# Edge part of a graph kernel: one of four scalings moved to ScalarE, products put behind the sums, two loops unrolled by four

## What was changed

ScalarE scales the last pair (slots 6 and 7) in 32 activations with a scale per partition. The loops of ScalarE and TensorE run over four units with constant buffer numbers; the number of units is rounded up to a multiple of four, which 116 is. TensorE makes all four products of unit u+3 after the sums of unit u, with the two turns of u+4 between them. VectorE scales three units ahead and three pairs only, the ring of scaled units has four places instead of three, and the number of units of the next tile is read inside `finish`.

```diff
-RING = 3
+RING = 4
...
                     wait(s_nbr_free, i * SETS + b + 1)
+                    wait(s_pair1_act, i * SETS + b + 1)
...
             def product(unit, k, seen):
 
                 pe.wait_ge(s_tTc, seen * 2 + k // 2 + 2)
-                pe.wait_ge(s_wfree, seen * 4 + k + 1)
+                if k % 2 == 0:
+                    pe.wait_ge(s_pair0_free, seen * 2 + k // 2 + 1)
+                elif k == 1:
+                    pe.wait_ge(s_pair1_act, seen + SETS)
+                else:
+                    pe.wait_ge(s_pair1_dve, seen + 1)
                 pe.sem_inc(s_settled_pe, 1)
                 for j in range(2):
                     lo = (2 * k + j) * P
-                    mm = pe.matmul(pw[:, 2 * (k % 2) + j, :], one(termsT[:, bass.ds(unit, 1), lo:lo + P]), wk[:],
-                                   start=True, stop=True)
-                mm.then_inc(s_w, 1)
+                    mm = pe.matmul(pw[:, 2 * (k % 2) + j, :], termsT[:, unit, lo:lo + P], wk[:], start=True, stop=True)
+                mm.then_inc(s_w_act if k == 3 else s_w, 1)
...
-            for u in range(2):
+            for half in range(2):
+                turn(0, half, 0)
+            for u in range(3):
                 for half in range(2):
-                    turn(u, half, u)
-            for k in range(4):
-                product(0, k, 0)
-            for half in range(2):
-                turn(0, half, 2)
-            for k in range(4):
-                product(1, k, 1)
-            for half in range(2):
-                turn(1, half, 3)
-            for k in range(2):
-                product(0, k, 2)
-            total = pe.value_load(levels[0:1, NT:NT + 1], min_val=1, max_val=MANY)
-            pe.reg_mov(step, 0)
-            with pe.Fori(0, total) as _s:
-                u = pe.snap(step, min_val=0, max_val=MANY)
-                even = pe.snap(u % 2, min_val=0, max_val=1)
-                odd = pe.snap((u + 1) % 2, min_val=0, max_val=1)
-                sums(pe.snap(u % RING, min_val=0, max_val=RING - 1), u)
-                for k in range(2, 4):
-                    product(even, k, u + 2)
-                turn(even, 0, u + LEAD)
-                product(odd, 0, u + 3)
-                turn(even, 1, u + LEAD)
-                product(odd, 1, u + 3)
-                pe.reg_add(step, step, 1)
+                    turn((u + 1) % 2, half, u + 1)
+                for k in range(4):
+                    product(u % 2, k, u)
+            quads = pe.value_load(levels[0:1, NT + 2:NT + 3], min_val=1, max_val=MANY)
+            with pe.Fori(0, quads) as i:
+                for b in range(SETS):
+                    u = i * SETS + b
+                    sums(b % RING, u)
+                    product((b + 3) % 2, 0, u + 3)
+                    product((b + 3) % 2, 1, u + 3)
+                    turn(b % 2, 0, u + LEAD)
+                    product((b + 3) % 2, 2, u + 3)
+                    turn(b % 2, 1, u + LEAD)
+                    product((b + 3) % 2, 3, u + 3)
...
-                here = attention(ring)
+                here = eo[:, ring, :].rearrange("p (c m o) -> p c m o", m=2, o=FEAT)[:, :, 0, :]
                 act.activation(here, here, ACT.Exp).then_inc(s_ex, 1)
+
+            def last_pair(ring, held, seen):
+
+                act.wait_ge(s_nbr_ok, seen + 1)
+                act.wait_ge(s_w_act, seen + 1)
+                act.sem_inc(s_settled_act, 1)
+                wide = 2 * FEAT
+                for j in range(SLOT - 2, SLOT):
+                    for c in range(FEAT):
+                        lo = j * 2 * CH + c * wide
+                        done = act.activation(eo[:, ring, lo:lo + wide], pw[:, j - 4, c * wide:(c + 1) * wide], ACT.Copy,
+                                              scale=nbr[:, held, j * FEAT + c:j * FEAT + c + 1])
+                done.then_inc(s_pair1_act, 1)
...
+            for u in range(2):
+                high(u, u + 2, u + 2)
+                middle(u, u + 2)
+                last_pair(u, u, u)
+                for half in range(2):
+                    turned(u, half, u + 2)
             fading(0, 0)
             powers(0, 0)
-            for half in range(2):
-                turned(0, half, 2)
-            high(1, 3, 3)
-            middle(1, 3)
-            for half in range(2):
-                turned(1, half, 3)
-            total = act.value_load(levels[0:1, NT:NT + 1], min_val=1, max_val=MANY)
-            act.reg_mov(step, 0)
-            with act.Fori(0, total) as _s:
-                u = act.snap(step, min_val=0, max_val=MANY)
-                even = act.snap(u % 2, min_val=0, max_val=1)
-                odd = act.snap((u + 1) % 2, min_val=0, max_val=1)
-                high(even, act.snap(u % SETS, min_val=0, max_val=SETS - 1), u + LEAD)
-                fading(odd, u + 1)
-                middle(even, u + LEAD)
-                powers(act.snap((u + 1) % RING, min_val=0, max_val=RING - 1), u + 1)
-                for half in range(2):
-                    turned(even, half, u + LEAD)
-                act.reg_add(step, step, 1)
+            quads = act.value_load(levels[0:1, NT + 2:NT + 3], min_val=1, max_val=MANY)
+            with act.Fori(0, quads) as i:
+                for b in range(SETS):
+                    u = i * SETS + b
+                    high(b % 2, b, u + LEAD)
+                    last_pair((b + 2) % RING, (b + 2) % SETS, u + 2)
+                    fading((b + 1) % 2, u + 1)
+                    middle(b % 2, u + LEAD)
+                    powers((b + 1) % RING, u + 1)
+                    for half in range(2):
+                        turned(b % 2, half, u + LEAD)
...
             def scaled(ring, held, seen):
 
                 dve.wait_ge(s_nbr_ok, seen + 1)
-                for k in range(4):
-                    dve.wait_ge(s_w, seen * 4 + k + 1)
+                for k in range(3):
+                    dve.wait_ge(s_w, seen * 3 + k + 1)
                     dve.sem_inc(s_settled_dve, 1)
                     h_src = nbr[:, bass.ds(held, 1), 2 * k * FEAT:(2 * k + 2) * FEAT].rearrange("p u c -> p (u c)")
                     dve.tensor_tensor(eo[:, bass.ds(ring, 1), k * 4 * CH:(k + 1) * 4 * CH]
                                       .rearrange("p r (c f) -> p (r c) f", f=2 * FEAT),
                                       pw[:, 2 * (k % 2):2 * (k % 2) + 2, :].rearrange("p b (c f) -> p (b c) f", f=2 * FEAT),
                                       h_src.unsqueeze(2).broadcast_to([P, 2 * FEAT, 2 * FEAT]),
-                                      ALU.mult).then_inc(s_wfree, 1)
-
-            def peaks(ring, first, old, new):
+                                      ALU.mult).then_inc(s_pair1_dve if k == 1 else s_pair0_free, 1)
+
+            def peaks(ring, first, old, new, seen):
 
                 def wide(v):
                     return v.rearrange("p (c o) -> p c o", o=FEAT)
 
                 before = bank[0][:, bass.ds(old * CH, CH)]
                 after = bank[0][:, bass.ds(new * CH, CH)]
+                dve.wait_ge(s_pair1_act, seen + SETS + 1)
+                dve.sem_inc(s_settled_dve, 1)
...
+                dve.reg_mov(units, dve.value_load(levels[0:1, bass.ds(tile + 1, 1)], min_val=1, max_val=E))
...
+            scaled(2, 2, 2)
+            dve.drain().then_inc(s_nbr_free, 1)
+            peaks(0, 0, 1, 0, 0)
             left = dve.alloc_register("dve_left")
             dve.reg_mov(step, 0)
+            units = dve.alloc_register("dve_units")
+            dve.reg_mov(units, dve.value_load(levels[0:1, 0:1], min_val=1, max_val=E))
             with dve.Fori(0, NT) as t:
-                n = dve.value_load(levels[0:1, bass.ds(t, 1)], min_val=1, max_val=E)
+                n = dve.snap(units, min_val=1, max_val=E)
                 with dve.Fori(0, n) as level:
                     u = dve.snap(step, min_val=0, max_val=MANY)
                     even = dve.snap(u % 2, min_val=0, max_val=1)
                     odd = dve.snap((u + 1) % 2, min_val=0, max_val=1)
                     held = dve.snap(u % SETS, min_val=0, max_val=SETS - 1)
-                    later = dve.snap((u + 2) % SETS, min_val=0, max_val=SETS - 1)
+                    later = dve.snap((u + 3) % SETS, min_val=0, max_val=SETS - 1)
                     here = dve.snap(u % RING, min_val=0, max_val=RING - 1)
                     following = dve.snap((u + 1) % RING, min_val=0, max_val=RING - 1)
-                    third = dve.snap((u + 2) % RING, min_val=0, max_val=RING - 1)
+                    fourth = dve.snap((u + 3) % RING, min_val=0, max_val=RING - 1)
                     dve.reg_sub(left, n, level)
                     dve.reg_alu(left, left, 2, ALU.min)
                     within = dve.snap(dve.snap(left, min_val=1, max_val=2) - 1, min_val=0, max_val=1)
                     weighted(here, u)
                     rest_one(even, held, u + LEAD)
-                    peaks(following, within, even, odd)
+                    peaks(following, within, even, odd, u + 1)
```

(82 more changed lines are left out.)

## The program it belongs to

```python
def _L1_gnn_ref(feat, efeat, W_msg, b_msg, W_attn, b_attn, src, dst):
    w_m = (efeat @ W_msg + b_msg).reshape(E, in_f, -1)      # 16 x 16 per edge
    w_a = (efeat @ W_attn + b_attn).reshape(E, in_f, -1)
    h_src = feat[src][:, :, None]
    e1 = w_m * h_src
    e2 = w_a * h_src
    seg_max = jax.ops.segment_max(e2, dst, num_segments=N)
    ex = jnp.exp(e2 - seg_max[dst])
    denom = jax.ops.segment_sum(ex, dst, num_segments=N)
    attn = ex / denom[dst]
    ft = jax.ops.segment_sum(e1 * attn, dst, num_segments=N)
    return ft.sum(axis=1)
...
x = _layernorm(x + _L0_gnn_ref(x, edge_index, ...))
x = _layernorm(x + _L1_gnn_ref(x, edge_attr_16, W_msg, b_msg, W_attn, b_attn, src, dst))
```

## The kernel as it stood

| | |
|---|---|
| median of three runs | 3067.08 us (3060.31 to 3071.99) |
| the profiled execution: time, span | 3063.7 us, 3061.9 us |
| busy: TensorE matmul, weight load | 2193.4 us (72%), 827.4 us (27%) |
| busy: VectorE | 2370.3 us (77%) |
| busy: ScalarE, GpSimd | 731.2 us (24%), 1296.5 us (42%) |
| 1500 to 2000 us, inside the edge part: TensorE, VectorE, ScalarE busy | 384.89, 450.35, 132.84 us of 500 |
| granted TensorE clock from 1500 to 2000 us | 0.81 |

### Its profile

How to read it: one execution, slowest core, us unless ns; L and a number is a source line. 1 busy time by engine, 2 the same in 40 slices (tenths; PEclk the granted TensorE clock), 3 DMA queues, 4 the chain that set the end, 5 groups by cost and what they waited for, 6 DMA issues and landing times.

```text
span 3061.9 us, 39805 instructions
## 1 busy us (share of the span) xinstructions
PE 2193.4 (72%) x5634; PEld 827.4 (27%) x5635; DVE 2370.3 (77%) x4619; ACT 731.2 (24%) x1140; POOL 1296.5 (42%) x1553
## 2 busy tenths in 40 slices
PE   0675777757797287787777777778777777777772
PEld 0111111102233133333333333333333333333331
DVE  6785888865201399899898888989898888889884
ACT  0114333311000122222222222222222222222221
POOL 2000000031554655555555555555555555555553
PEclk9855555556897588788787878788787878788876
DMA  2000000000000000000000000000000000000010
GB/s 34 6 0 23 0 0 0 0 1 7 17 12 14 11 9 8 9 9 8 8 8 8 8 8 8 9 8 8 9 8 9 8 8 8 8 8 9 8 8 9
DMA packets 87254, 26.27 MB, mean 9 GB/s; under 512 B 63117, under 2 KB 84223, under 8 KB 87103
## 3 DMA queue, kind: packets, MB, share of 16 engines
q0 software_dynamic: 37824, 18.62, 4.6%
q1 hardware_dynamic: 49327, 6.96, 1.5%
q10 hardware_dynamic: 80, 0.43, 0.0%
HBM read 23.30 MB, written 2.51 MB: 8 GB/s over the span
## 4 chain that ended last, share of the span: by engine, by line
issue 29%; DVE 25%; PE 18%; DVEq 15%; PEldq 4%; another core or an unknown queue 3%; POOL 2%; PEld 2%; ACT 2%; DMA 1%; ACTq 1%; SPq 0%; POOLq 0%
PE psum_acc L776 9%; DVE eo L1348 6%; DVEq L1393 5%; DVE top L1361 3%; DVE eo L1375 2%; PE pw L676 2%; DVE top L1364 2%; DVE eo L1384 2%; DVEq L1371 2%; PEldq L654 2%; PE pw L673 2%; PE pw L672 2%; DVEq L1363 2%; PEld bank L642 2%
## 5 line engine op out<-in xcount | busy, mean ns | idle before, releaser
L776 PE MATMUL psum_acc<-eo,ident 128*128 x1856 | 1068.5, 740 | 217.6 <-DVE eo L1384 215.8
L601 POOL DMA_INDIRECT nbr<-table,rec x960 | 937.9, 977 | 292.5 <-issue 292.5
L776 PEld LDWEIGHTS psum_acc<-eo,ident 128*128 128x128 f32 x1856 | 436.6, 243 | 824.0 <-issue 823.9
L1348 DVE TENSOR_TENSOR eo<-pw,nbr 128x1024 f32 (+1 forms) x472 | 555.2, 1217 | 81.3 <-issue 47.6
L642 PE MATMUL bank<-hot 128*128 128x500 bf16 x974 | 452.8, 596 | 213.0 <-DVE hot L1102 170.0
L1100 DVE TENSOR_SCALAR hot<-iota_key,near_key 128x500 bf16<-128x500 f16 x974 | 338.9, 348 | 136.6 <-issue 70.5
L765 PE MATMUL pw<-wk,termsT 100*128 100x512 bf16 x948 | 310.6, 418 | 157.1 <-issue 87.1
L596 POOL DMA_INDIRECT attr<-in_edge_attr_dram,rec x120 | 151.1, 1259 | 625.6 <-DMA rec<-unit_recs 615.7
L1384 DVE TENSOR_TENSOR eo<-eo x232 | 273.8, 1222 | 65.2 <-issue 65.2
L1375 DVE TENSOR_TENSOR eo<-eo,bank (+1 forms) x117 | 266.4, 2277 | 0.0
L946 ACT ACTIVATE eo<-eo (+1 forms) x117 | 223.5, 1910 | 171.0 <-issue 132.3
(11 more groups left out here) (211 smaller groups left out, 1587.4 us busy)
## 6 DMA issues: line engine op xcount, KB each, us to landing
nbr<-table,rec POOLq DMA_INDIRECT x960
rec<-unit_recs SPq DMA_DIRECT2D x122, 8.0 KB, 1.5
attr<-in_edge_attr_dram,rec POOLq DMA_INDIRECT x120
unit_recs<-place SPq DMA_DIRECT2D x27, 64.0 KB
shared<-key_row SPq DMA_DIRECT2D x1, 1600.0 KB, 6.5
counts<-in_dst_dram SPq DMA_DIRECT2D x1, 448.0 KB
counts<-in_src_dram SPq DMA_DIRECT2D x1, 448.0 KB
place<-in_src_dram,at_i POOLq DMA_INDIRECT x26, 2.5
```

Of the source, the lines that this page charges most:

```text
L601: pool.indirect_dma_start(nbr[:, b, j * FEAT:(j + 1) * FEAT], None, table, bass.IndirectOffsetOnAxis(ap=rec[:, b, j:j + 1], axis=0)).then_ ...
L776: mm = pe.matmul(psum_acc[:], ident[:], one(eo[:, bass.ds(ring, 1), j * 2 * CH:(j + 1) * 2 * CH]), start=(j == 0), stop=(j == SLOT - 1))
L1348: dve.tensor_tensor(eo[:, bass.ds(ring, 1), k * 4 * CH:(k + 1) * 4 * CH] .rearrange("p r (c f) -> p (r c) f", f=2 * FEAT), pw[:, 2 * (k % ...
```

## On the chip

The changed kernel takes 3188.69 us (median of 8 runs, 3186.9 to 3195.08) against 3067.73 us before: the ratio is 1.04 (95% interval 1.0388 to 1.0412), 121 us slower. The profiled execution has a span of 3188.1 us, 126.2 us longer than before.

The account below looks back on a forecast made before the run. The prediction took VectorE as the limit before and its wait for a product behind TensorE's sums afterwards. It added 95 us for that wait and took 25 us back at tile ends, forecasting 3135 us, range 3040 to 3190.

Parts of the forecast that it names:

- the new wait: VectorE's scaling waits for a product behind TensorE's sums: start 11.4 us instead of 8.95, unit 0.8 us longer, 95 us over 116.
- 25 us back at the tile ends: Reading the next tile's count early hides perhaps 1 us of a 1.93 us VectorE gap at each of 25 tile ends.
- VectorE set the pace before: Before the change VectorE hardly waits; a plain unit around the one shown takes 15.8 us in the mean.
- One scaling less on VectorE: Removing one of VectorE's four scalings saves 1.2 us a unit, 140 us over 116 units, if VectorE stays the limit.
- ScalarE would have room for the 32 small scalings: ScalarE's 32 small scalings take about 8 us; with 4.6 us of its own work it fits in 16 us.
- The way to a faster kernel: TensorE's sums at the higher clock throughout take 6.9 us, the unit 14.3, the kernel about 2880 us; chance of faster 0.24.

## Looking back

### Why the prediction was right in its cause and short in its size

The main cause of the slower time is the order of TensorE's queue. The products that VectorE scales in a unit now stand behind that unit's sums, so the first scaling waits for the sums: it begins 11.67 us into a unit instead of 9.10. With the first product alone moved back ahead of the sums, all else as changed, the kernel took 3050.6 us instead of 3188.69.

The prediction named this wait; what failed is the size of its sum. It reckoned with 95 us for the new wait, 25 us back at the tile ends and nothing for filling the pipeline, 70 us in all; these terms measured 124, 9 and 8 us, and the kernel became 121 us slower. All three erred the same way, and 3188.69 us lies within 2 us of the end of the range given.

- **VectorE set the pace before: right.** VectorE was busy 450 of 500 us, and its scalings waited 15 us in all for products between 1100 and 2900 us.
- **One scaling less on VectorE would save 1.2 us a unit: right, and kept.** With that pair given back to VectorE and the new order left, the unit grew from 16.82 to 18.08 us and the kernel to 3342.77 us. The saving is real and smaller than the cost of the order: those 3342.77 us are 275 us above the kernel before. What the unrolled loops and the lead of three units are worth by themselves no run shows; the sums start 0.28 us earlier in a unit than before.
- **The new wait would lengthen the unit by 0.8 us: right in kind, too small.** The prediction put the start of scaling at 11.4 us and the unit at 16.6; the means are 11.67 and 16.82, against 15.75 before. From the start of the sums at 1.57 us to the first scaling it allowed 9.8 us; the sums (9.37 us) and the hand-over through the first product to VectorE (0.94 us) took 10.3 us, of which sums that start earlier, at 1.36 us, gave back 0.2. How it split its 9.8 us between the sums and the hand-over it does not say. The three scalings and the accumulation, put at 5.2 us, took 5.2. This gives 1.07 us a unit, 124 us over 116 units, where 95 were forecast.
- **Reading the next tile's count early would give back 1 us at each of 25 tile ends: the weakest term.** A tile end added 5.00 us to a unit before (20.75 less 15.75) and 4.65 after (21.47 less 16.82): 0.35 us each, 9 us in all instead of 25. VectorE's idle time there fell from 1.93 to 1.25 us, less than the 1 us forecast, and 0.4 us of it reappeared inside the tile's end, ahead of its last reduction (0.59 us instead of 0.17), where the count is now read.
- **Filling the pipeline was left out.** Three units instead of two are scaled before the loop. From VectorE's first split of attributes to its first weighting it takes 73.28 us instead of 65.27: 8 us once. In the five other runs with three units it takes 70.3 to 74.7 us; which part of the filling costs the time was not tested. The first weighting is 11.6 us later (1074.76 instead of 1063.20), but 3.5 us of that are there already at the first split, before anything is filled; why is not known, and the run with one product put back, which fills in the same way, has 0.5 us of it.
- **The sum of the measured terms** is 124 - 9 + 8 = 123 us, against 121 between the medians. Between the two profiled spans it is 126 us, which hold the 3.5 us of the later start.
- **ScalarE would have room for the 32 small scalings: right.** They were put at 8 us and took 5.8. With them cut to 1.27 us a unit, by leaving out 15 of 16 source features, the kernel took 3196.2 us: no gain.
- **The way to a faster kernel, sums at the high clock throughout: it did not happen, but its mechanism is real.** After the change TensorE stands idle 3.5 us ahead of the sums, and the granted clock of the edge part is 0.79 instead of 0.81, between its levels of 1.2 and 2.4 GHz; the sums last 9.37 us, hardly different from 9.20. With nine matmuls of no use put into that gap the granted clock was 0.91, the sums 7.68 us and the kernel 3028.62 us.

The Trainium skill, "TensorE: Matmul & The Clock Gate", section "Loop structure matters more than you think", says that the loop nest decides whether matmuls keep the full clock. The traces agree: the same sums, in a loop that leaves the gap and in one that fills it, ran in stretches with a granted clock of 0.79 and 0.91.

### What to carry to other kernels

When work is taken off the busiest engine, look at what its remaining work will wait for: here the scalings began 2.6 us later in each unit, for 1.2 us of work saved. A product waits for whatever TensorE's program has ahead of it, so results that another engine needs early belong ahead of a long accumulation, even when all of them cannot be: one product of the three moved ahead was worth 138 us here. To size such a change, add up the new chain from the traced starts and the hand-over between engines, not from the busy times alone, and count the pipeline's filling.

### What was not expected of the hardware

Adding work made the kernel faster: nine added matmuls a unit brought the time from 3188.69 to 3028.62 us, because the granted clock in the sums rose and the sums were on the path.

The small activations overlap: 32 of 32 columns took 5.79 us, 0.18 us apiece, though one that stands alone has 0.29 us, as in this line of ScalarE's timeline after the change:

```profile
2047.62 0.29 ACT L957 ACTIVATE eo<-pw,nbr 128x32 f32<-128x32 f32 x1 [0.35 <-issue]
```

The Trainium skill, "ScalarE: Activation LUTs", section "What ACT_TABLE_LOAD costs", gives 186 ns and 0.833 ns a column, 93 ns more for a pointer operand, and an overlap of about 93 ns between neighbours. By it an estimate for 32 columns with a scale per partition is 306 ns alone and 213 ns in a row; the trace has 290 and 181 ns, so the overlap is somewhat larger here.

ScalarE copies the turned terms in two halves. In the run whose added matmuls waited for the second copy (3077.7 us), that copy now and then started 2 to 3 us after the matmuls that it waits for, put down by the profile to a releaser that it can't name. In the changed kernel, where the sums start 1.36 us into a unit in the mean and never later than 1.4, such a delay held back no sums. What releases the copy stays open.
